# VectorE work of a three-phase graph kernel moved, split and interleaved, with its vector products halved by edge tiles

## Chip, cores and metric

The kernel runs on one core of one Trainium2 chip. The metric is device time in microseconds of one launch, the median of several runs.

## What is computed

A graph layer over 6250 nodes of 256 features and 206,250 edges, all float32. Nodes are normalised; a message-passing branch and a mixer branch are added to x; a mixture of two experts follows. Cut to what matters here:

```python
xn = _layernorm(x)
# message passing (node index "src" collects, "dst" is read)
ys, yv = xn_s @ w1_s * inv, einsum(xn_v, w1_v) * inv         # 64 scalars, 64 x 3 vectors a node
w = silu(silu(edge_attr_8 @ fc_w1) @ fc_w2) @ fc_w3           # wA, wB, wC, wD, 64 each, an edge
es, ev = ys[dst], yv[dst]
m0a = wA * es * sh0                       # scalar
m0b = wD * sum_d(ev * sh1) * INV_SQRT3    # the dot product
m1a = wB * es * sh1                       # 3 x 64, "raised"
m1b = wC * ev * sh0                       # 3 x 64, "vectors"
n = segment_sum(concat(m0a, m0b, m1a, m1b), src)              # 512 numbers a node
g = norm(n / sqrt(deg) @ w2 + own part)
# mixer, per node: 1536 numbers in 16 groups x (q, k, v) x 32
q, k = relu(q), relu(k)
att = v * sum_d(k) * q / (sum(v) + 1e-15)        # each a factor kap per node
f = proj(expmap0(att @ w_res * gam + b_res))     # = tanh(norm) / norm, clipped
x = x + g + f
x = x + experts(_layernorm(x))
```

## The kernel before

Four phases follow each other, each a block of five instruction streams that meet by semaphores.

**phase_sort** (0 to about 2150 us) makes a 262-number row per edge (256 weights, four of `sh`, source, destination) and scatters it into `sorted_d`, in buckets of 128 nodes. It has 101 steps of 16 tiles of 128 edges, `step` with eight places j. GpSimd issues 16 indirect DMAs a step (L535), each when its rows are made (`scaled`, on ScalarE for even places, on VectorE for odd ones, L623 and L626) and its addresses known (`places`, L599 to L611, where L611 waits until the older scatters have landed). Beside it, as `extra(j)`, other work is spread: node products, a convolution, and in 49 steps the mixer, one tile of 128 nodes a step, `mix(t, place, ahead)`, places 0 to 15 in its own step and 16 to 31 in the next. VectorE's part of the mixer is `keys_values` (L772 relu of the keys into `kr`, L773 the product `qv`), the sum L809, `factor` (L779 to L785 make `kap`, L787 makes `den`), three reciprocals of parts of `den` (L816, places 15, 17, 19), and `attention` (L794 to L800, place 21). ScalarE copies and squares, and takes roots (L973); TensorE transposes the result at place 25.

**phase_gather** (2150 to 4495 us) has 428 ring steps of four tiles of edges (512 edges, two windows of 256), `ring_steps`, with four buffers `k` of everything. For each step: SP loads the sorted rows into `pay[k]`; GpSimd gathers `y[k]` by four indirect DMAs (L1261), having waited for the loads, for the products of four steps ago to have read `y[k]`, and for ScalarE's dots; ScalarE makes twelve products for the dot (L1370) and evicts two windows (L1379); TensorE adds messages to nodes by one-hot matrices (L1431), after `msg_rdy`. VectorE's order in a step is written out:

```python
ring_steps(dve, finish, (dot1, 1), (sources, 0), (dot2, 1), (top, 0), (dot3, 1), (vectors, 0), (raised, 0))
```

The second number is a lag: the dot of step s-1 is finished during step s. `dot1` (L1317), `dot2` (L1322) and `dot3` (L1328, which sets `msg_rdy`) read PSUM banks; `sources` (L1280, twice) reads `lane_p` in PSUM; `top` (L1290, wA and wB at once, blocks 0 and 7 of the message), `vectors` (L1297) and `raised` (L1307, from block 7) have both inputs in SBUF. `part`, `mid` and `pay` lie in SBUF; `whole` and `ends` in PSUM. Each eight steps `finish` completes a tile of the mixer: SP loads it and x, VectorE scales and adds the bias (L1336), ScalarE squares, takes a root (L1398) and a tanh (L1401), each after a table load, VectorE clips, inverts (L1340 to L1347) and adds x (L1349), and SP stores it back to `mix_d`.

**phase_tail** has 49 tiles in a pipeline that is unrolled by lags, `tile_steps_unrolled`: transposes and products on TensorE, `node` (L1537), `added` (L1546), `inverse`, `moments`, `stats` and `normed` (L1567) on VectorE, squares and roots on ScalarE, one product on GpSimd (L1520). SP loads tile i of `mix_d` (x and mixer together) once the tile's transposes are done. **phase_experts** follows and isn't touched.

## Time and profile before

| | us |
|---|---|
| median of 3 runs | 5013.77 (5003.67 to 5024.12) |
| profiled execution | 5002.91, span 5000.7 |
| TensorE matmul busy | 4190.2 (84%) |
| VectorE busy | 3783.7 (76%) |
| ScalarE busy | 3314.5 (66%) |
| GpSimd busy | 3475.2 (69%) |
| DMA, mean | 159 GB/s |

Busy shares are averages over stages with different limits; the matmuls' ends are modelled. In a group of instructions the reader finds the line of the kernel, the engine, what is written and read, the count, the busy time, the mean length, and the idle time ahead of them with what ended it. In a timeline, each row is a start, a length and an instruction (or some merged, "x2"), with idle time in brackets; "issue" is time in which the engine waited for nothing that the profile shows.

### The profile page before, as it was taken

What the parts mean: (1) busy time and instruction counts of PE and PEld (TensorE: products, weight loads), DVE (VectorE), ACT (ScalarE), POOL (GpSimd) and SP (SyncE); (2) the same over time, 40 slices, a digit from 0 to 9 for tenths busy, and PEclk for the clock granted to TensorE, in tenths of its full rate; (3) what the DMA queues carried; (4) which work ended last, traced back from release to release, by engine and by line L of the source; (5) the groups of instructions that cost most, each with busy time, mean ns of one, the idle gap of its engine ahead of it and who ended that gap; (6) DMA issues with size and microseconds to landing.
All of it is one profiled execution on the core that took longest, in us unless ns stands there. A gap on an engine that the chain in (4) does not pass through costs nothing. (4 is left out here: it accounts for less than half of the span.)

```text
span 5000.7 us, 105247 instructions
## 1 busy us (share of the span) xinstructions
PE 4190.2 (84%) x16332; PEld 2299.5 (46%) x16333; DVE 3783.7 (76%) x8510; ACT 3314.5 (66%) x10451; POOL 3475.2 (69%) x3494
## 2 busy tenths in 40 slices
PE   4888989878888888758888888888888888888898
PEld 3666555566666666512222222222222222226566
DVE  8766666788889888858888788888887888878223
ACT  5454333377777777448878788788877888877221
POOL 4777777777777777767777777777777777762500
PEclk9999999999999999979999999999999999999999
DMA  4444444444444444357777777777777777763000
GB/s 135 138 155 155 153 150 149 139 137 134 133 134 134 133 134 133 116 158 206 208 206 206 204 205 203 203 210 207 207 205 204 207 207 203 208 170 109 30 17 26
DMA packets 511289, 796.29 MB, mean 159 GB/s; under 512 B 167271, under 2 KB 283879, under 8 KB 510956
## 3 DMA queue, kind: packets, MB, share of 16 engines
q1 hardware_dynamic: 351212, 351.88, 26.8%
q0 software_dynamic: 159744, 441.38, 25.8%
q14 instruction: 297, 2.43, 0.2%
q8 instruction: 36, 0.59, 0.1%
HBM read 524.47 MB, written 268.45 MB: 159 GB/s over the span
## 5 line engine op out<-in xcount | busy, mean ns | idle before, releaser
L1261 POOL DMA_INDIRECT region_c<-y_d,scratch x1712 | 1782.1, 1041 | 553.7 <-issue 416.9
L1431 PE MATMUL ring<-region_c,scratch 128*128 128x512 f32 x3424 | 1740.0, 631 | 364.4 <-DVE region_c L1328 363.8
L535 POOL DMA_INDIRECT sorted_d<-scratch x1616 | 1591.5, 985 | 549.6 <-issue 493.5
L1037 PE MATMUL ring<-scratch 128*128 128x256 f32 x3232 | 895.9, 401 | 249.8 <-DVE scratch L626 156.2
L1431 PEld LDWEIGHTS ring<-region_c,scratch 128*128 128x128 f32 x3424 | 591.8, 193 | 1009.6 <-issue 1009.6
L1370 ACT ACTIVATE bank<-region_c,scratch 128x64 f32<-128x64 f32 x3424 | 956.0, 302 | 23.3 <-DMA region_c<-y_d,scratch 23.0
L1037 PEld LDWEIGHTS ring<-scratch 128*128 128x128 f32 x3232 | 574.7, 192 | 518.7 <-DVE scratch L626 225.4
L1379 ACT ACTIVATE acc<-ring x857 | 503.5, 588 | 459.9 <-PE ring L1431 345.2
L1370 ACT ACTIVATE scratch<-region_c,scratch 128x64 f32<-128x64 f32 x1712 | 574.4, 336 | 5.8 <-issue 5.1
L1290 DVE TENSOR_TENSOR region_c<-region_c,scratch 128x512 f32<-128x512 f32 x428 | 296.4, 693 | 329.3 <-DMA region_c<-y_d,scratch 326.7
L1307 DVE TENSOR_TENSOR region_c<-region_c,scratch 128x768 f32<-128x768 f32 x428 | 420.0, 981 | 0.0
L1297 DVE TENSOR_TENSOR region_c<-region_c,scratch 128x768 f32<-128x768 f32 x428 | 406.6, 950 | 0.0
L1413 PEld LDWEIGHTS ring<-scratch 1*128 1x128 bf16 x860 | 78.0, 91 | 689.3 <-issue 668.5
L1280 DVE SCALAR_TENSOR_TENSOR scratch<-bank,scratch 128x256 f32<-128x256 f32 x856 | 370.2, 473 | 3.7 <-DMA scratch<-sorted_d 3.7
L869 ACT ACTIVATE scratch<-ring 128x512 f32<-128x512 f32 x201 | 120.0, 597 | 354.1 <-PE ring L1028 353.5
L1413 PE MATMUL ring<-scratch 1*128 1x512 bf16 x860 | 335.0, 390 | 20.4 <-DVE scratch L1268 20.4
L864 ACT ACTIVATE scratch<-ring 128x512 f32<-128x512 f32 x202 | 120.4, 596 | 289.4 <-PE ring L1023 280.5
L611 DVE TENSOR_SCALAR scratch<-scratch 128x8 uint32<-128x8 f32 x202 | 37.1, 184 | 322.6 <-DMA sorted_d<-scratch 320.4
L891 ACT ACTIVATE scratch<-ring,scratch 128x128 f32<-128x128 f32 x808 | 250.3, 364 | 16.1 <-PE ring L1037 15.7
L1317 DVE TENSOR_TENSOR scratch<-bank,scratch 128x256 f32<-128x256 f32 x428 | 178.6, 417 | 108.2 <-ACT bank L1370 107.6
L585 DVE TENSOR_TENSOR scratch<-bank,scratch 128x1024 bf16<-128x1024 f32 x202 | 245.4, 1215 | 0.0
L1023 PE MATMUL ring<-scratch 128*128 128x128 f32 x1616 | 229.0, 288 | 8.8 <-DMA scratch<-in_w_fc_dram 8.8
(306 smaller groups left out, 6385.8 us busy)
## 6 DMA issues: line engine op xcount, KB each, us to landing
scratch<-sorted_d SPq DMA_DIRECT2D x856, 262.0 KB, 3.5
region_c<-y_d,scratch POOLq DMA_INDIRECT x1712
sorted_d<-scratch POOLq DMA_INDIRECT x1616
region_c<-conv_d SPq DMA_DIRECT2D x49, 384.0 KB
conv_d<-acc SPq DMA_DIRECT2D x72, 256.0 KB, 2.4
scratch<-in_a_dram SPq DMA_DIRECT2D x101, 64.0 KB
y_d<-acc SPq DMA_DIRECT2D x49, 128.0 KB
sc_d<-acc SPq DMA_DIRECT2D x49, 128.0 KB
```

The lines of the kernel that those rows point to most:

```text
L535: pool.indirect_dma_start(e.sorted_d, bass.IndirectOffsetOnAxis(ap=idx[:, slot:slot + 1], axis=0), rows[:, slot], None).then_inc(put[slot] ...
L891: act.activation(r[:, k, 0::3], w[:, k, 0::2], ACT.Copy, scale=sh[h][:, 2 * q + k, 0:1])
L1037: mm = pe.matmul(bank_w[s][:, k * D:(k + 1) * D], h2T[h][:, q * P:(q + 1) * P], w3z[:, k], start=True, stop=True)
L1261: pool.indirect_dma_start(y[k][:, t], None, e.y_d, bass.IndirectOffsetOnAxis(ap=pay[k][:, t, DST:DST + 1].bitcast(U32), axis=0)).then_inc( ...
L1280: dve.scalar_tensor_tensor(out=hot[k][:, own_t], in0=lane_p.rearrange("p (o n) -> p o n", o=1).broadcast_to([P, 2, P]), scalar=col(lows, 2 ...
L1290: dve.tensor_tensor(blocks(k)[:, :, 0::7], y[k][:, :, 0:MUL].rearrange("p t (o u) -> p t o u", o=1).broadcast_to([P, TP, 2, MUL]), pay[k][ ...
L1297: dve.tensor_tensor(blocks(k)[:, :, 4:7], y[k][:, :, MUL:D].rearrange("p t (c u) -> p t c u", c=3), pay[k][:, :, 3 * MUL:D].rearrange("p t ...
L1307: dve.tensor_tensor(blocks(k)[:, :, 1:4], blocks(k)[:, :, 7:8].broadcast_to([P, TP, 3, MUL]), pay[k][:, :, SH + 1:SH + 4].rearrange("p t ( ...
L1370: last = act.activation(out, y[k][:, t, MUL * (c + 1):MUL * (c + 2)], ACT.Copy, scale=pay[k][:, t, SH + 1 + c:SH + 2 + c])
L1379: act.activation(e.acc[:, bass.ds(out, 2 * D)], e.ring[:, bass.ds(bank, 2 * D)], ACT.Copy).then_inc(evicted, 1)
L1413: return pe.matmul(bank, zeros[0:1, 0:P], zeros[0:1, :], start=True, stop=True)
L1431: mm = pe.matmul(e.ring[:, bass.ds(now, 512)], hot[k][:, t], msg[k][:, t], start=False, stop=(t % 2 == 1), skip_group_check=True)
```

## The change

Four things are edited together.

1. In the mixer of phase_sort, `kr` (relu of the keys) and `den` (v times kap plus 1e-15) are made by ScalarE, at its places 10 and 15, instead of VectorE. The reciprocals of `den` move to places 17, 19 and 21 and wait for ScalarE, `attention` to 22, ScalarE's square of it from 24 to 25.
2. In phase_gather, `top` is split: `factor` multiplies y by wB into `scaled`, in the free half of the PSUM bank of `whole`, and `raised` reads it there; `top` makes block 0 alone, later in the order.
3. `finish` keeps the load, L1336, the sum of squares (into `stat`) and the store. Root, tanh, clips and quotient are made for all tiles at once at the head of phase_tail; there `joined` adds the scaled mixer tile to x, which is loaded as a second transfer a tile.
4. `vectors` and `raised` work on two of the four edge tiles each, and their halves are interleaved. The new order is:

```python
ring_steps(dve, finish, (dot1, 1), (sources, 0), (dot2, 1), (factor, 0), (dot3, 1), (vectors(0), 0),
           (raised(0), 0), (top, 0), (vectors(1), 0), (raised(1), 0))
```

The diff, without declarations, counters and ScalarE's and VectorE's head of the tail:

```diff
@@ -769,7 +771,6 @@
                 free(dve, att_rdy, t)
-                mark(dve.tensor_scalar(kr, qkv[:, :, 1], 0.0, None, ALU.max))
                 mark(dve.scalar_tensor_tensor(out=qv, in0=qkv[:, :, 0], scalar=0.0, in1=qkv[:, :, 2], op0=ALU.max,
...
@@ -777,23 +778,19 @@
                 mark(dve.tensor_scalar(r2, r2, MIN_NORM, None, ALU.max))
+                dve.wait_ge(mv, LINKS * t + 3)
+                mark(dve.reciprocal(r2, r2))
                 dve.wait_ge(mv, LINKS * t + 4)
-                mark(dve.reciprocal(r2, r2))
+                mark(dve.tensor_scalar(r2, r2, ATANH_MAXN, 1.0, ALU.mult, ALU.min))
                 dve.wait_ge(mv, LINKS * t + 5)
-                mark(dve.tensor_scalar(r2, r2, ATANH_MAXN, 1.0, ALU.mult, ALU.min))
-                dve.wait_ge(mv, LINKS * t + 6)
                 mark(dve.tensor_tensor(kap, r2[:, 0:1], r2[:, 1:2], ALU.min))
-                dve.wait_ge(mv, LINKS * t + 7)
-                mark(dve.tensor_scalar(den, qkv[:, :, 2], kap, MIN_NORM, ALU.mult, ALU.add))
-                dve.wait_ge(mv, LINKS * t + 8)
-                dve.sem_inc(cat_used, 1)
             def attention(t):
-                dve.wait_ge(mv, LINKS * t + 11)
+                dve.wait_ge(mv, LINKS * t + 9)
                 mark(dve.scalar_tensor_tensor(out=qv, in0=qv, scalar=kap, in1=den, op0=ALU.mult, op1=ALU.mult))
                 mark(dve.tensor_scalar(ks, ks, kap, kap, ALU.mult, ALU.mult))
-                dve.wait_ge(mv, LINKS * t + 13)
+                dve.wait_ge(mv, LINKS * t + 11)
                 free(dve, t_done, t)
...
@@ -805,16 +802,17 @@
                 if place == 11:
-                    dve.wait_ge(mv, LINKS * t + 1)
+                    dve.wait_ge(mix_a, 2 * t + 1)
                     mark(dve.tensor_reduce(ks, kr, AX.X, ALU.add))
                 if place == 13:
                     factor(t)
-                if place in (15, 17, 19):
-
-                    n = (place - 15) // 2
+                if place in (17, 19, 21):
+
+                    n = (place - 17) // 2
+                    dve.wait_ge(mix_a, 2 * t + 2)
                     part = den[:, (0, 6, 11)[n]:(6, 11, GROUPS)[n]]
                     mark(dve.reciprocal(part, part))
-                if place == 21:
+                if place == 22:
                     attention(t)
...
@@ -959,7 +957,8 @@
                     if n == 0:
-                        free(act, cat_used, t)
+                        free(act, mv, LINKS * (t - 1) + 1)
+                        free(act, mix_a, 2 * t)
                     act.activation(cat[:, at:at + w], bank[:, 0:w], ACT.Copy).then_inc(m_out, 1)
...
@@ -967,6 +966,12 @@
                     square(1).then_inc(m_sq, 1)
+                if place == 10:
+                    free(act, mv, LINKS * (t - 1) + 2)
+                    act.activation(kr, qkv[:, :, 1], ACT.Relu).then_inc(mix_a, 1)
+                if place == 15:
+                    act.wait_ge(mv, LINKS * t + 6)
+                    act.activation(den, qkv[:, :, 2], ACT.Identity, scale=kap, bias=tiny).then_inc(mix_a, 1)
                 if place == 11:
...
@@ -1187,7 +1192,8 @@
     ends = [e.banks[TP + 1 + k % 2][:, :].rearrange("p (t c u) -> p t c u", t=TP, c=2) for k in range(TP)]
-    whole = e.banks[TP + 3][:, 0:TP * MUL].rearrange("p (t u) -> p t u", t=TP)
+    whole, scaled = (e.banks[TP + 3][:, h * TP * MUL:(h + 1) * TP * MUL].rearrange("p (t u) -> p t u", t=TP)
+                     for h in range(2))
     big = Arena(e.C, 2 * NP)
...
@@ -1254,7 +1258,7 @@
                 pool.wait_ge(pay_ld[k], 32 * it + 32)
-                free(pool, prod, 3 * (s + 1 - TP) - 1)
+                free(pool, prod, 6 * (s + 1 - TP) - 1)
                 free(pool, dot_rdy, s + 1 - TP)
...
@@ -1283,32 +1287,43 @@
                                              op0=ALU.add, op1=ALU.is_equal).then_inc(hot_rdy, 1)
-            def top(it, k):
+            def factor(it, k):
                 for t in range(TP):
                     dve.wait_ge(y_in[k][t], PUT + 16 * it + 16)
-                dve.tensor_tensor(blocks(k)[:, :, 0::7],
-                                  y[k][:, :, 0:MUL].rearrange("p t (o u) -> p t o u", o=1).broadcast_to([P, TP, 2, MUL]),
-                                  pay[k][:, :, 0:2 * MUL].rearrange("p t (x u) -> p t x u", x=2),
-                                  ALU.mult).then_inc(prod, 1)
-
-            def vectors(it, k):
-
-                dve.tensor_tensor(blocks(k)[:, :, 4:7],
-                                  y[k][:, :, MUL:D].rearrange("p t (c u) -> p t c u", c=3),
-                                  pay[k][:, :, 3 * MUL:D].rearrange("p t (o u) -> p t o u", o=1
-                                                                    ).broadcast_to([P, TP, 3, MUL]),
-                                  ALU.mult).then_inc(prod, 1)
-
-            def raised(it, k):
-
-                s = TP * it + k
-                dve.wait_ge(prod, 3 * s + 1)
-                dve.tensor_tensor(blocks(k)[:, :, 1:4],
-                                  blocks(k)[:, :, 7:8].broadcast_to([P, TP, 3, MUL]),
-                                  pay[k][:, :, SH + 1:SH + 4].rearrange("p t (c o) -> p t c o", o=1
-                                                                        ).broadcast_to([P, TP, 3, MUL]),
-                                  ALU.mult).then_inc(prod, 1)
+                dve.tensor_tensor(scaled, y[k][:, :, 0:MUL], pay[k][:, :, MUL:2 * MUL], ALU.mult).then_inc(prod, 1)
+
+            def top(it, k):
+
+                dve.tensor_tensor(blocks(k)[:, :, 0], y[k][:, :, 0:MUL], pay[k][:, :, 0:MUL], ALU.mult
+                                  ).then_inc(prod, 1)
+
+            def vectors(h):
+
+                ht = slice(2 * h, 2 * h + 2)
+
+                def product(it, k):
+                    dve.tensor_tensor(blocks(k)[:, ht, 4:7],
+                                      y[k][:, ht, MUL:D].rearrange("p t (c u) -> p t c u", c=3),
+                                      pay[k][:, ht, 3 * MUL:D].rearrange("p t (o u) -> p t o u", o=1
+                                                                         ).broadcast_to([P, 2, 3, MUL]),
+                                      ALU.mult).then_inc(prod, 1)
+                return product
+
+            def raised(h):
+
+                ht = slice(2 * h, 2 * h + 2)
+
+                def product(it, k):
+                    s = TP * it + k
+                    dve.wait_ge(prod, 6 * s + 1)
+                    dve.tensor_tensor(blocks(k)[:, ht, 1:4],
+                                      scaled[:, ht].rearrange("p t (o u) -> p t o u", o=1
+                                                              ).broadcast_to([P, 2, 3, MUL]),
+                                      pay[k][:, ht, SH + 1:SH + 4].rearrange("p t (c o) -> p t c o", o=1
+                                                                             ).broadcast_to([P, 2, 3, MUL]),
+                                      ALU.mult).then_inc(prod, 1)
+                return product
             def dot1(it, k):
...
@@ -1324,7 +1339,7 @@
                 dve.wait_ge(own, 2 * s + 2)
-                dve.wait_ge(prod, 3 * s + 3)
+                dve.wait_ge(prod, 6 * s + 6)
                 dve.tensor_tensor(blocks(k)[:, :, 7], whole, pay[k][:, :, 2 * MUL:3 * MUL], ALU.mult
...
@@ -1332,29 +1347,17 @@
                 if g == 0:
-                    dve.wait_ge(fin_ld, 32 * u + 32)
+                    dve.wait_ge(ft_ld, 16 * u + 16)
                     dve.scalar_tensor_tensor(out=mix_t, in0=mix_t, scalar=col(gam, u), in1=bres, op0=ALU.mult,
-                                             op1=ALU.add).then_inc(fin, 1)
-                if g == 2:
-                    dve.wait_ge(fin_n, 2 * u + 1)
-                    dve.tensor_scalar(far, far, MIN_NORM, None, ALU.max).then_inc(fin, 1)
-                    dve.wait_ge(fin, FIN * u + 2)
-                    dve.reciprocal(near, far).then_inc(fin, 1)
-                if g == 4:
-                    dve.wait_ge(fin_n, 2 * u + 2)
-                    dve.tensor_scalar(bent, bent, MAXN, None, ALU.min).then_inc(fin, 1)
-                    dve.wait_ge(fin, FIN * u + 4)
-                    dve.tensor_tensor(near, near, bent, ALU.mult).then_inc(fin, 1)
-                    dve.wait_ge(fin, FIN * u + 5)
-                    dve.scalar_tensor_tensor(out=mix_t, in0=mix_t, scalar=near, in1=x_t, op0=ALU.mult, op1=ALU.add
-                                             ).then_inc(xm_rdy, 1)
+                                             op1=ALU.add).then_inc(ft, 1)
             dve.wait_ge(gam_a, 1)
             link = linker(dve, gam_v)
             link(dve.tensor_scalar(o2, o2, MIN_NORM, None, ALU.max))
             link(dve.reciprocal(gam, o2))
             link(dve.tensor_scalar(gam, gam, ATANH_MAXN, 1.0, ALU.mult, ALU.min))
-            ring_steps(dve, finish, (dot1, 1), (sources, 0), (dot2, 1), (top, 0), (dot3, 1), (vectors, 0), (raised, 0))
+            ring_steps(dve, finish, (dot1, 1), (sources, 0), (dot2, 1), (factor, 0), (dot3, 1), (vectors(0), 0),
+                       (raised(0), 0), (top, 0), (vectors(1), 0), (raised(1), 0))
         @block.scalar
...
@@ -1392,13 +1395,9 @@
                 if g == 1:
-                    act.wait_ge(fin, FIN * u + 1)
-                    act.activation(junk, mix_t, ACT.Square, accum_out=near).then_inc(fin_s, 1)
-                    act.wait_ge(fin_s, u + 1)
-                    act.activation(far, near, ACT.Sqrt).then_inc(fin_n, 1)
-                if g == 3:
-                    act.wait_ge(fin, FIN * u + 2)
-                    act.activation(bent, far, ACT.Tanh).then_inc(fin_n, 1)
+                    act.wait_ge(ft, u + 1)
+                    free(act, ft_sq, u)
+                    act.activation(junk, mix_t, ACT.Square, accum_out=col(nf2, u)).then_inc(ft_sq, 1)
             act.activation(o2, o2, ACT.Sqrt).then_inc(gam_a, 1)
...
@@ -1500,13 +1501,14 @@
                 free(sp, x1, 2 * (i + 1 - NX))
-                sp.dma_start(raw(e, i), e.mix_d[i * P:(i + 1) * P, :]).then_inc(x_ld[i % NX], 16)
+                sp.dma_start(raw(e, i), io["x"][i * P:(i + 1) * P, :]).then_inc(x_ld[i % NX], 16)
+                sp.dma_start(mixed[:, i % NX], e.mix_d[i * P:(i + 1) * P, :]).then_inc(x_ld[i % NX], 16)
                 if i + G7 < NT:
                     load_own(i + G7)
             for k in range(G7):
                 sp.wait_ge(own_ld[k], OWN0 + 16 * (NT // G7))
             for k in range(NX):
-                sp.wait_ge(x_ld[k], X0 + 16 * len(range(k, NT, NX)))
+                sp.wait_ge(x_ld[k], X0 + 32 * len(range(k, NT, NX)))
         @block.gpsimd
...
@@ -1540,12 +1548,17 @@
                 dve.wait_ge(gm, i + 1)
-                dve.wait_ge(x_ld[i % NX], X0 + 16 * (i // NX + 1))
+                dve.wait_ge(xm, i + 1)
                 for h, part in enumerate((slice(0, MUL), slice(MUL, D))):
                     x = raw(e, i)[:, part]
                     dve.scalar_tensor_tensor(out=x, in0=made(e, i)[:, part], scalar=norm[:, i, h:h + 1], in1=x,
                                              op0=ALU.mult, op1=ALU.add).then_inc(x1, 1)
+            def joined(i):
+                dve.wait_ge(x_ld[i % NX], X0 + 32 * (i // NX + 1))
+                dve.scalar_tensor_tensor(out=raw(e, i), in0=mixed[:, i % NX], scalar=col(dl, i), in1=raw(e, i),
+                                         op0=ALU.mult, op1=ALU.add).then_inc(xm, 1)
+
             def inverse(i):
...
@@ -1567,7 +1580,7 @@
                                   ).then_inc(x2, 1)
-            tile_steps_unrolled((node, 2), (added, 5), (inverse, 4), (moments, 7), (stats, 6), (spread, 8), (normed, 9))
+            tile_steps_unrolled((node, 2), (added, 5), (joined, 4), (inverse, 4), (moments, 7), (stats, 6), (spread, 8), (normed, 9))
             dve.wait_ge(summed, NT)
```

## Rows read from the trace of the kernel before

**Rows 1.** Busy time by window: us and instructions per engine, clock, DMA share, GB/s
```profile
core 0: us, PE busy (x) PEld busy (x) DVE busy (x) ACT busy (x) POOL busy (x), PEclk, DMA share, GB/s
...
110.00:900.00 790.00, 696.01 (x3692) 492.36 (x3693) 527.34 (x1379) 350.16 (x1074) 600.17 (x624) 0.98 0.45 149
...
1000.00:1990.00 990.00, 820.55 (x5077) 656.02 (x5076) 876.44 (x2066) 752.41 (x2064) 757.07 (x756) 0.98 0.41 134
...
2160.00:4540.00 2380.00, 2009.90 (x4486) 692.97 (x4486) 1910.44 (x3800) 1875.89 (x6390) 1790.53 (x1727) 0.97 0.71 202
4540.00:4580.00 40.00, 40.00 (x291) 29.07 (x288) 37.72 (x147) 36.04 (x163) 11.47 (x18) 1.00 0.41 120
```

**Rows 2.** Costliest groups, whole span: busy us, mean ns, idle before, releaser
```profile
L1261 POOL DMA_INDIRECT region_c<-y_d,scratch x1712 | 1782.1, 1041 | 553.7 <-issue 416.9
...
L1290 DVE TENSOR_TENSOR region_c<-region_c,scratch 128x512 f32<-128x512 f32 x428 | 296.4, 693 | 329.3 <-DMA region_c<-y_d,scratch 326.7
L1307 DVE TENSOR_TENSOR region_c<-region_c,scratch 128x768 f32<-128x768 f32 x428 | 420.0, 981 | 0.0
L1297 DVE TENSOR_TENSOR region_c<-region_c,scratch 128x768 f32<-128x768 f32 x428 | 406.6, 950 | 0.0
```

**Rows 3.** Groups of instructions by line, 2600 to 4100 us
```profile
L1261 POOL DMA_INDIRECT region_c<-y_d,scratch x1107 | 1150.4, 1039 | 350.7 <-issue 269.7 <-DVE region_c L1307 51.0 <-DMA scratch<-sorted_d 15.6
...
L1290 DVE TENSOR_TENSOR region_c<-region_c,scratch 128x512 f32<-128x512 f32 x276 | 191.1, 692 | 191.1 <-DMA region_c<-y_d,scratch 189.3
...
L1328 DVE TENSOR_TENSOR region_c<-bank,scratch 128x256 f32<-128x256 f32 x276 | 115.4, 418 | 0.0
...
L1398 ACT ACT_TABLE_LOAD x35 | 44.9, 1283 | 0.6
```

**Rows 4.** The gathers' line: least, median and greatest length in ns
```profile
L1261 POOL DMA_INDIRECT region_c<-y_d,scratch x1107: 940/946/2567, 2599.0 to 4098.8; - x185
```

**Rows 5.** Timeline, three places where a gather and a VectorE instruction overlap
```profile
3006.18 0.68 DVE L1290 TENSOR_TENSOR region_c<-region_c,scratch 128x512 f32<-128x512 f32 x1
...
3006.52 1.16 POOL L1261 DMA_INDIRECT region_c<-y_d,scratch  x1 [0.30 <-issue]
...
4455.88 0.42 DVE L1328 TENSOR_TENSOR region_c<-bank,scratch 128x256 f32<-128x256 f32 x1
4455.95 0.94 POOL L1261 DMA_INDIRECT region_c<-y_d,scratch  x1 [0.30 <-issue]
...
4457.08 0.95 DVE L1307 TENSOR_TENSOR region_c<-region_c,scratch 128x768 f32<-128x768 f32 x1
4457.19 1.66 POOL L1261 DMA_INDIRECT region_c<-y_d,scratch  x1 [0.30 <-DMA scratch<-sorted_d]
```

**Rows 6.** Timeline, VectorE: products of one step, and dot2 two steps on
```profile
3000.41 0.69 DVE L1290 TENSOR_TENSOR region_c<-region_c,scratch 128x512 f32<-128x512 f32 x1 [0.78 <-DMA region_c<-y_d,scratch]
...
3010.37 0.42 DVE L1322 TENSOR_TENSOR bank<-bank,scratch 128x256 f32<-128x256 f32 x1
```

**Rows 7.** Timeline, sort stage beside the mixer: VectorE and GpSimd
```profile
1505.76 0.69 DVE L773 SCALAR_TENSOR_TENSOR region_c<-region_c 128x512 f32<-128x512 f32 x1
...
1510.28 0.17 DVE L611 TENSOR_SCALAR scratch<-scratch 128x8 uint32<-128x8 f32 x1 [1.45 <-DMA sorted_d<-scratch]
...
1505.85 1.43 POOL L535 DMA_INDIRECT sorted_d<-scratch  x1 [0.30 <-DVE scratch L626]
```

**Rows 8.** Timeline, VectorE in the tail: steady, and near its end
```profile
4556.17 0.63 DVE L1567 TENSOR_SCALAR acc<-acc,scratch 128x256 f32<-128x256 f32 x1
4556.73 0.47 DVE L1537 SCALAR_TENSOR_TENSOR acc<-ring,scratch 128x256 f32<-128x256 f32 x1
...
4558.39 0.63 DVE L1567 TENSOR_SCALAR acc<-acc,scratch 128x256 f32<-128x256 f32 x1
...
4615.89 0.39 DVE L1567 TENSOR_SCALAR acc<-acc,scratch 128x256 f32<-128x256 f32 x1
```

**Rows 9.** Timeline, head of the tail: the weights' wait
```profile
4511.91 0.43 DVE L1530 TENSOR_SCALAR scratch<-scratch 128x512 f32<-128x512 f32 x1 [10.22 <-DMA scratch<-in_w_node_dram]
```

57 lines of the change are left out of this document (34 added, 23 removed).

## The prediction

> **What bounds the kernel now.** I read the span by stage first: busy time by window [rows 1]. The reader is to see that before 4540 us no engine is full over a stage, and that GpSimd (POOL) does one thing all the way: an indirect DMA after the other, scatters (L535) in the sort, gathers (L1261) behind it. Then the costliest groups [rows 2] and the same for 2600 to 4100 us [rows 3]: 1107 gathers are busy for 1150.4 us with 350.7 idle before them, together the whole 1500. That is 1.355 us a gather, and 5.42 for a ring step of four. Behind every gather lie 0.30 us, whatever goes on [rows 5]; 0.30 x 1107 = 332 of the 350.7. POOL so waits under 19 us in 1500 for anybody: it is the pace of the gathering stage.
>
> What can shrink is the length of a gather: 940 ns at least, median 946, longest 2567 [rows 4], mean 1041 [rows 2]. (1041 - 946) x 1712 = **163 us** is stretch. The timeline shows what stretches [rows 5]. L1290 runs from 3006.18 to 3006.86; the gather begun at 3006.52 ends at 3007.68, 0.82 behind it. L1307 runs from 4457.08 to 4458.03; the gather of 4457.19 ends at 4458.85, again 0.82 behind. L1290, L1297 and L1307 have both inputs in SBUF. Beside L1328, with one input in PSUM, the gather of 4455.95 takes 0.94. So a gather that meets a VectorE instruction with two SBUF inputs waits for its end and needs 0.82 more; alone it needs 0.95, so the first 0.13 are harmless, and an instruction of length d catches over w = d - 0.13.
>
> The Trainium skill (SBUF - State Buffer, Who interferes with whom) says that a VectorE instruction with two SBUF inputs contends with a GpSimd instruction that reads SBUF, and the loser blocks until the other's end; by that rule, the trace agrees. The same section infers the opposite of descriptor generation: `tensor_tensor` takes only the read interface, and generation needs the write interface. By that the products would stretch no gather; rows 5 speak against it, and it is the fourth rival.
>
> **Gathering loop, products.** The price of being caught goes with w squared over 2 (chance to fall in, times the mean rest). Before: d = 0.69, 0.95, 0.98 [rows 2], w = 0.56, 0.82, 0.85, sum 0.157 + 0.336 + 0.361 = 0.854. After: 512 elements cost 0.693 and 768 cost 0.950, 1.0 ns an element on a base of 0.18 [rows 2]; so `factor` and `top` (256) 0.44 each, a half of `vectors` (384) 0.565. `raised` now reads `scaled` in PSUM and one SBUF tile, as L1328 does, and drops out. Sum: 2 x 0.31²/2 + 2 x 0.44²/2 = 0.290, or 0.34 of before. 163 x 0.34 = 55 stay: **-108 us**; a step becomes 5.42 - 0.25 = 5.17. Ends: nothing stays, -163; or half the effect, -54, since places in this ring aren't random (L1290 is released by the landing of gathers, 189 us of waits [rows 3]).
>
> What VectorE pays: one behind the other, instructions start 0.07 sooner than durations say (L1567 at 4556.17 lasts 0.63, L1537 starts at 4556.73) [rows 8]. Old products 2.62 - 3 x 0.07 = 2.41; new 2 x 0.44 + 4 x 0.56 - 6 x 0.07 = 2.70, +0.29 a step. VectorE is busy 1910 of 2380 us [rows 1], 4.4 a step, so 4.7 in 5.17: hidden by POOL. No row has a half of `raised`; L1328 (0.418, PSUM) against 0.44 for the same size says that PSUM is no dearer [rows 3]. Bounds 0.50 to 0.60, of no weight while hidden; without the cover +0.29 x 428 = +124.
>
> A second loop is near: products(k), dot3(k-1), two windows on TensorE, eviction and dot(k+1) on ScalarE, dot1, `sources`, dot2, products(k+2). L1290 starts at 3000.41, L1322 at 3010.37 [rows 6]; with its 0.42 - 0.07 products(k+2) could start at 3010.72, 10.31 us for two steps, 5.15 each. Only `factor` (0.44) instead of L1290 (0.69) now stands ahead of dot3: 10.06, 5.03 each, still below 5.17.
>
> **The finish moved out of the loop.** ScalarE loses two table loads a tile (1283 ns; L1398 is shown, L1401 has the other) [rows 3], VectorE five instructions, SP one of three transfers. POOL waited for none of them: 0 us. What hides them is POOL's pace; with it gone it would be a gain, in the second loop.
>
> **Sort stage.** While the mixer runs, a scatter takes 757.07/756 = 1.001; ahead of it 600.17/624 = 0.962 [rows 1]: 0.039 x 756 = 30 us of stretch. One place shows [rows 7]: L773 (two SBUF inputs, 1505.76 to 1506.45) and the scatter of 1505.85, 1.43 long. L772 and L787 leave VectorE for ScalarE, so L773 would start 0.33 sooner and catch 0.14 instead of 0.47; but attention now comes one place later, which pushes L773 back by about as much. I take half, **-15 us**; ends -30 and +10. New waits: L809 waits for ScalarE's relu with the placing (L599 to L611) queued behind; L611 had 1.45 idle ahead of it [rows 7], which covers a late relu. The reciprocals wait for ScalarE's `den`, with `scaled` (which feeds the scatters) behind them. TensorE's transposes wait for the later attention, with its next row products behind. ScalarE is busy 752 of 990 us [rows 1], so 5 us of a tile's 21 are free, and it gets two instructions of 512 elements (0.69 on VectorE, L773). Cover gone: about 1 us a tile, +49.
>
> **Tail.** A tile takes 2.22 us, L1567 at 4556.17 and 4558.39 [rows 8], and VectorE is busy 37.72 of 40 [rows 1], idle 0.12 of a tile. `joined` adds a product of 256 elements, 0.47 as L1537 has it, 0.40 from start to start: (0.40 - 0.12) x 49 = **+14 us**. Ends: L1567 takes 0.63 in the steady stretch and 0.39 at the end [rows 8], 0.24 more when something is in its way; if `joined` and the additions get this as well, (0.40 + 2 x 0.24) x 49 = +43; if the shift frees L1567, 14 - 12 = +2. The bulk root, tanh and four small links come ahead of L1530, which waited 10.2 us for its weights [rows 9]; two table loads (2.6) and six links of under 0.5 make under 6: hidden, else +5. The root's table comes back once: **+1**. The extra load joins SP's queue in front of the next own rows, at a DMA share of 0.41 [rows 1]: hidden by the four tiles between load and use.
>
> **Sum.** -108 - 15 + 14 + 1 = -108. The profiled execution took 5002.9 (span 5000.7), which gives 4895; the median of the runs lies 10.9 above it, at 5013.8, so **4906**.
>
> **Rivals.** (1) The second loop takes over. For: 5.03 and 5.17 are 3% apart, and the waits for landings can't all be made up. Against: it also loses the table loads. If it holds the step so that half of the 108 goes: 5013.8 - 54 - 15 + 15 = 4960. Here belongs that the change doesn't do what it says, `raised` catching from PSUM too: four halves, sum 0.096 + 0.387 = 0.48, ratio 0.57, -70, 4944. (2) The shorter ones dodge. `factor` begins where L1290 did, 0.25 shorter, and a gather caught for 0.21 as that of 3006.52 is free. If 15 of the 163 stay: 4866. (3) **Slower**: the ring locks badly. Four instructions catch instead of three; if in each step one gather is caught in full by `factor` (0.31) and one by a half of `vectors` (0.44), the stretch is 0.75 a step against 163/428 = 0.38: +0.37 x 428 = +158, with the tail +173, 5187. It decides from 0.42 us of stretch a step on. For it: places aren't random. Against: lengths that catch fall from 2.62 to 2.01 a step, the longest from 0.98 to 0.565. (4) **No change**: stretch comes with descriptor writing, as the inference has it, whatever VectorE does; only the tail counts, +15, 5029.
>
> **Chances.** Forecast 0.55, (1) 0.22, (2) 0.13, (3) 0.05, (4) 0.05. Range 4835 to 4980: above, half the gather gain, none in the sort, a tail of +20; below, case (2) with -30 in the sort and +2 in the tail. A measurement here can tell about 0.5% (25 us) from no change. Of (1), 0.03 lies within that: faster 0.87, same 0.07 (with part of (4)), slower 0.06.
>
> **What would show it.** Right: L1261 near 0.98 on the mean (1.041 before) with its 0.30 behind each; a ring step of 5.17; L535 near 0.98 beside the mixer; 2.5 us a tile in the tail. Wrong: long gathers ending 0.82 behind `factor` and the halves as often as before (3), or behind `raised` (1); POOL idle beyond 0.30 for VectorE, ScalarE or a load (1); scatters waiting for ScalarE's or VectorE's rows; long gathers beside nothing (4).

## The result, and the profile after

The changed kernel takes 4971.1 us (median of four runs, 4968.1 to 4972.0) beside 5014.4 us for the kernel before: ratio 0.9913, 95% interval 0.9898 to 0.9927. It is 43 us faster where 108 were forecast. The profiled execution has a span of 4970.2 us (5000.7 before).

The stages, read off the first and last instruction of each in the two traces: the last scatter starts at 2122.8 us instead of 2143.2 (20 earlier, 15 forecast). From the first to the last gather it takes 2295 us instead of 2323 (28 less, **108 forecast**). The tail, from its first weight product to the last `normed`, takes 129.4 instead of 112.5 (17 more, 15 forecast). So one term is far off.

The costliest groups over the whole span (count | busy us, mean ns | idle before, releaser), beside [rows 2]:

```profile
L1265 POOL DMA_INDIRECT region_c<-y_d,scratch x1712 | 1668.9, 975 | 639.2 <-issue 426.2
...
L1306 DVE TENSOR_TENSOR region_c<-region_c,scratch 128x384 f32<-128x384 f32 x856 | 468.8, 548 | 0.0
L1320 DVE TENSOR_TENSOR region_c<-bank,scratch 128x384 f32<-128x384 f32 x856 | 468.7, 548 | 0.0
...
L1294 DVE TENSOR_TENSOR bank<-region_c,scratch 128x256 f32<-128x256 f32 x428 | 184.7, 432 | 271.3 <-DMA region_c<-y_d,scratch 271.0
```

A gather has a mean of 975 ns (1041 before, 978 forecast): the stretch fell by 1782.1 - 1668.9 = 113 us, what the forecast took off. But the idle time before the gathers rose from 553.7 to 639.2, by 85.5 us, and the forecast had nothing there. 113 - 85 = 28. The reader is to see that the work got shorter and the waits took the time: POOL was no longer what set the pace.

The gathers from 2600 to 4100 us, and what their idle time ended with (us, times), beside [rows 3, 4]:

```profile
L1265 POOL DMA_INDIRECT region_c<-y_d,scratch x1118: 941/949/1502, 2599.4 to 4099.9; - x187
...
  issue: 277.6, 890
  DVE region_c L1320: 76.4, 87
  DVE region_c L1306: 26.9, 65
```

L1320 is `raised`. It looks as if the gathers waited for it, but it only ended closest before them. The first gather of step s waits for the products of step s-4, done some 10 us earlier (median 10.3), and for its pay load. One place of the timeline shows which (start us, length us, in brackets the idle time before):

```profile
2973.64 0.42 DVE L1332 TENSOR_TENSOR scratch<-bank,scratch 128x256 f32<-128x256 f32 x1 [2.43 <-ACT bank L1373]
...
2975.43 0.42 DVE L1343 TENSOR_TENSOR region_c<-bank,scratch 128x256 f32<-128x256 f32 x1
...
2976.66 4.66 SPq L1238 DMA_DIRECT2D scratch<-sorted_d  x3
...
2980.02 0.95 POOL L1265 DMA_INDIRECT region_c<-y_d,scratch  x1 [0.31 <-issue]
2982.78 0.95 POOL L1265 DMA_INDIRECT region_c<-y_d,scratch  x1 [1.81 <-DVE region_c L1320]
```

dot3 (L1343) of step 152 ends at 2975.85. That frees a pay buffer; SyncE issues the load of step 156 from 2976.66 on; the first gather of step 156 starts at 2982.78 with 1.81 us idle ahead of it, 6.9 us behind dot3. And dot3 was late, because dot1 (L1332) had waited 2.43 us for ScalarE's dots. ScalarE a few us earlier:

```profile
2964.37 0.60 ACT L1382 ACTIVATE acc<-ring  x1 [0.64 <-issue]
2970.19 0.60 ACT L1382 ACTIVATE acc<-ring  x1 [5.22 <-PE ring L1430]
```

5.22 us of nothing between two evictions. The same stretch by line, with ScalarE's sequencer (ACTq; count, lengths in ns, first and last start in us):

```profile
L129 ACTq COMPARE_BRANCH  x1: 45/45/45, 2964.4 to 2964.4; - x1
L129 ACTq FUSED_REGOPS  x1: 78/78/78, 2966.9 to 2966.9; - x1
...
L1382 ACTq FUSED_REGOPS  x2: 60/60/60, 2964.3 to 2968.3; - x2
...
L1368 ACTq FUSED_REGOPS  x1: 43/43/43, 2970.2 to 2970.2; - x1
```

L129 is the line of the ring loop, eight steps a turn. Between the branch (2964.4) and the next instruction (2966.9) lie 2.5 us, and between the eviction's registers (2968.3) and the next (2970.2) 1.9 more, in which ScalarE's sequencer shows nothing. Sorting the steps by their place in a turn shows what that does. This is the mean idle time in ns before the first gather of a step, over steps 24 to 399, by s modulo 8, from the gathers' records:

```
                          0     1     2     3     4     5     6     7
before                  350   442   336   308   319   305   304   305
after                   500   333   461   408  1673   305   306   410
```

Of the 85 us, (1.67 - 0.32) x 53 turns = 72 at most (64 by the records of all 428 steps) stand ahead of the fifth step of a turn: the stop makes the turn's first dot3 late, and the load four steps on hangs on that dot3. ScalarE stood still behind the branch in the kernel before as well (median 3.2 us), but there the gathers did not wait for it.

The sort stage from 1000 to 1990 us, and the tail (timeline of VectorE, beside [rows 8]):

```profile
L536 POOL DMA_INDIRECT sorted_d<-scratch x774 | 753.0, 973 | 238.3 <-issue 213.3 <-ACT scratch L879 12.5 <-DVE scratch L627 7.8
```

```profile
4520.70 0.47 DVE L1545 SCALAR_TENSOR_TENSOR acc<-ring,scratch 128x256 f32<-128x256 f32 x1
4521.10 0.98 DVE L1554 SCALAR_TENSOR_TENSOR acc<-acc,scratch 128x64 f32<-128x64 f32 x2
4522.00 0.47 DVE L1559 SCALAR_TENSOR_TENSOR acc<-scratch,stat,acc 128x256 f32<-128x256 f32 x1
...
4522.93 0.39 DVE L1580 TENSOR_SCALAR acc<-acc,scratch 128x256 f32<-128x256 f32 x1
4523.24 0.47 DVE L1545 SCALAR_TENSOR_TENSOR acc<-ring,scratch 128x256 f32<-128x256 f32 x1
```

A scatter beside the mixer takes 0.973 instead of 1.001 us. A tile of the tail takes 2.54 us instead of 2.22.

### The profile page after: what moved, and what is told of

It is laid out like the page before. It is cut to its first block and busy times, and to the rows that moved or that the text cites. A ratio compares the mean times of both kernels' runs of the same rounds, so it can differ in the third digit from the quotient of the medians.

```text
span 4970.2 us, 105953 instructions
## 1 busy us (share of the span) xinstructions
PE 4241.5 (85%) x16332; PEld 2309.7 (46%) x16333; DVE 3783.1 (76%) x9505; ACT 3243.4 (65%) x10357; POOL 3341.9 (67%) x3494
## 3 DMA queue, kind: packets, MB, share of 16 engines
q14 instruction: 301, 2.46, 0.2%
## 5 line engine op out<-in xcount | busy, mean ns | idle before, releaser
L1265 POOL DMA_INDIRECT region_c<-y_d,scratch x1712 | 1668.9, 975 | 639.2 <-issue 426.2
L1430 PE MATMUL ring<-region_c,scratch 128*128 128x512 f32 x3424 | 1769.6, 641 | 311.0 <-DVE region_c L1343 307.8
L536 POOL DMA_INDIRECT sorted_d<-scratch x1616 | 1570.0, 972 | 550.7 <-issue 498.2
L1042 PE MATMUL ring<-scratch 128*128 128x256 f32 x3232 | 880.6, 398 | 191.2 <-DVE scratch L627 104.9
L1306 DVE TENSOR_TENSOR region_c<-region_c,scratch 128x384 f32<-128x384 f32 x856 | 468.8, 548 | 0.0
L1320 DVE TENSOR_TENSOR region_c<-bank,scratch 128x384 f32<-128x384 f32 x856 | 468.7, 548 | 0.0
L1294 DVE TENSOR_TENSOR bank<-region_c,scratch 128x256 f32<-128x256 f32 x428 | 184.7, 432 | 271.3 <-DMA region_c<-y_d,scratch 271.0
L1332 DVE TENSOR_TENSOR scratch<-bank,scratch 128x256 f32<-128x256 f32 x428 | 177.2, 414 | 124.3 <-ACT bank L1373 123.6
```

The costliest lines, as they stand in the source:

```text
L536: pool.indirect_dma_start(e.sorted_d, bass.IndirectOffsetOnAxis(ap=idx[:, slot:slot + 1], axis=0), rows[:, slot], None).then_inc(put[slot] ...
L1042: mm = pe.matmul(bank_w[s][:, k * D:(k + 1) * D], h2T[h][:, q * P:(q + 1) * P], w3z[:, k], start=True, stop=True)
L1265: pool.indirect_dma_start(y[k][:, t], None, e.y_d, bass.IndirectOffsetOnAxis(ap=pay[k][:, t, DST:DST + 1].bitcast(U32), axis=0)).then_inc( ...
L1306: dve.tensor_tensor(blocks(k)[:, ht, 4:7], y[k][:, ht, MUL:D].rearrange("p t (c u) -> p t c u", c=3), pay[k][:, ht, 3 * MUL:D].rearrange(" ...
L1320: dve.tensor_tensor(blocks(k)[:, ht, 1:4], scaled[:, ht].rearrange("p t (o u) -> p t o u", o=1).broadcast_to([P, 2, 3, MUL]), pay[k][:, ht ...
L1430: mm = pe.matmul(e.ring[:, bass.ds(now, 512)], hot[k][:, t], msg[k][:, t], start=False, stop=(t % 2 == 1), skip_group_check=True)
```

## The experiments

Each kernel was timed against the kernel before on its own chip, with a median of four runs (ten for the one without the halving). Gather stage (first to last gather), mean gather and idle are those of its profiled execution. Chips differ: the kernel before took 4995 to 5024 us on the five of these experiments. So kernels of different chips are compared here by their ratios or by the gather stages of their traces, and not by their times. The kernel after was measured three times, the third time as the padded kernel below:

```
kernel after, three pairs      ratio    gather stage, us
the result                     0.9913   2295
again, second chip             0.9895   2286
padded, third chip             0.9905   2284
```

**dot3 ahead of factor.**

```diff
-(dot1, 1), (sources, 0), (dot2, 1), (factor, 0), (dot3, 1), (vectors(0), 0),
+(dot1, 1), (sources, 0), (dot2, 1), (dot3, 1), (factor, 0), (vectors(0), 0),
```

> The kernel after with one change: in VectorE's order dot3 of the step before stands ahead of factor, so it no longer waits behind factor for the landing of this step's y. The pay load waits for dot3, and so do TensorE's windows. Theory A (load loop: after a group's last dot3 a pay load of some 6.5 us, then four gathers, then a landing of about 3 us, and the next dot3 stands behind that landing; it makes the first gather of a group start late): dot3 comes earlier by the wait for landing, the gathers' idle falls from 0.37 of mean towards 0.30 each, the step from 5.37 to between 5.1 and 5.2, 4971 becomes about 4870 to 4900. Theory B (the second loop: dot3, windows on TensorE, eviction and dot on ScalarE, dot1): the same sign, as dot3 leads that loop too, about 4880 to 4920. Theory C (DMA transfers are at what they can give beside each other, 205 GB/s in both kernels): no change, 4960 to 4980.

Measured: 4945.5, ratio 0.9911 [0.9884, 0.9937], the ratio of the kernel after. The gather stage took 2278 us, with shorter gathers (962 ns) and no less idle time (644.6 us). Dot3 came 4.54 us behind the last in the quick steps, but 8.05 at the turn, and the fifth step's first gather idled 2.46 us instead of 1.67. So the edit helped between the turns and the stop took it back: both A and B expected more.

**Without the halving.**

```diff
-ring_steps(..., (dot3, 1), (vectors(0), 0), (raised(0), 0), (top, 0), (vectors(1), 0), (raised(1), 0))
+ring_steps(..., (dot3, 1), (vectors, 0), (raised, 0), (top, 0))
```

> The kernel after without the halving: vectors and raised whole, one behind the other, top behind them; the other three changes stay. By the law of the catch (an instruction with two SBUF inputs and of length d catches gathers over d - 0.13 us) the lengths are 0.44, 0.95, 0.44, w squared over 2 is 0.048 + 0.336 + 0.048 = 0.432 against 0.290 with halves and 0.854 before: stretch 82 us instead of 55, a gather 0.994 on the mean instead of 0.975 to 0.978. If the length of a gather sets the step, this is 27 us slower than the kernel after: 4998. If something else sets it (theories A, B, C), the stretch is taken out of idle time and the time is within 10 us of 4971; and VectorE has two instructions less (2 x 0.11 us a step), which by theory A or B may give 10 to 40 us back: 4930 to 4975.

Measured: 4980.2, ratio 0.9969 [0.9955, 0.9983].

```profile
L1265 POOL DMA_INDIRECT region_c<-y_d,scratch x1712 | 1722.9, 1006 | 608.8 <-issue 421.6
```

The stretch is (1.006 - 0.946) x 1712 = 103 us, with halves 50: 53 more, where 27 were expected. Part of it was taken out of idle time (608.8 against 639.2), so that the gather stage is 24 to 35 us longer (2319 against 2284 to 2295). The ratios say 28 to 37 us (0.9969 against 0.9895 to 0.9913). The 27 us of the first case came about, as a larger stretch less some idle time.

**Eight pay buffers.**

```diff
-    pay = [ar.take(TP, ROW) for _ in range(TP)]
+    pay = Ring(pay_a, pay_b)                      # by the parity of the turn of four
-                free(sp, msg_rdy, s + 1 - TP)
+                free(sp, msg_rdy, s + 1 - 2 * TP)
```

> The kernel after with eight pay buffers instead of four, so that the load of step s waits for dot3 of step s-8 instead of s-4; nothing else is new (small tables share partitions of one tile to make room). Theory A (load loop): the first gather of a group no longer waits for its load, its gap falls from 0.54 to about 0.33, gathers idle 0.30 each, step 1.28 x 4 = 5.1 to 5.15, time about 4870 (4850 to 4900). Theory B (second loop): the step stays at 5.37, within 10 us of 4971, and the gathers wait for something else in the same amount. Theory C (DMA transfers): no change either, or up to 20 us slower as loads and landings meet more often.

Measured: 4870.6, ratio 0.9759 [0.9732, 0.9786].

```profile
L1283 POOL DMA_INDIRECT region_c<-y_d,scratch x1712 | 1683.6, 983 | 532.9 <-issue 458.5
...
2600.00:4100.00 1500.00, 1351.48 (x2907) 458.00 (x2908) 1296.65 (x3238) 1160.71 (x4150) 1145.74 (x1163) 0.97 0.73 213
```

Idle fell from 639.2 to 532.9, which is 0.311 a gather, nearly the 0.305 that is always there. The gather stage took 2204 us, 80 to 91 less than in the kernel after. By the ratios (0.9759 against 0.9895 to 0.9913) some 68 to 77 us are gained; that the time is the forecast 4870 is in part the chip's doing. Theory A holds: the gathers waited for their loads. Theory C falls, since the DMA engines then moved 213 GB/s where they had moved 205 in the kernel after. ScalarE still stood still at the turns; it reached nobody.

**Half of each load.**

```diff
                 for h in range(2):
+                    if h and not (isinstance(it, int) and it == 0):
+                        sp.sem_inc(pay_ld[k], 16)
+                        continue
```

> The kernel after with the second half of each step's pay load left out behind the first ring round (two of four edge tiles keep old rows; the semaphore is raised all the same), so half of the edges are computed with wrong rows. The load is shorter and the DMA traffic of the gathering stage falls by some 40 percent. Theory A: loads land about 2 to 3 us earlier, step 5.1 to 5.2, time 4870 to 4900. Theory C (DMA): landings get shorter as well, the same or more, 4850 to 4890. Theory B (second loop on VectorE, TensorE and ScalarE): no change, 4960 to 4980.

Measured: 4862.9, ratio 0.9746 [0.9717, 0.9774]. Idle is 533.6, gather 978. The gather stage took 2195 us. A shorter load does what an earlier one does, as A expects; B falls as the bound of this kernel.

**The kernel after again**, on a second chip.

> The kernel after as it is, on the same chip and in the same rounds as the next ones, so that they can be compared with it. Every theory: 4971 give or take what chips differ by (before was 5014 beside it and 4995 beside the first four experiments).

Measured: 4960.8 beside 5013.6, ratio 0.9895 [0.9879, 0.9912].

**Eight pay buffers in the kernel before.**

```diff
# before.py
-                free(sp, msg_rdy, s + 1 - TP)
+                free(sp, msg_rdy, s + 1 - 2 * TP)
```

> The kernel before with eight pay buffers instead of four and nothing of the change. In before POOL's idle time over the whole was 553.7 us in 1712 gathers, of which 1712 x 0.305 = 522 stand behind every gather whatever goes on. Theory A (the load loop was level with POOL's pace before the change, and only became the bound when the gathers got shorter): at most the other 32 us go, 10 to 32 faster than before, far from the 100 that the same edit gave behind the change. If eight buffers give some 100 us here too, then they do something else than take away a wait of the first gather, and theory A falls.

Measured: 5058.6, ratio 1.0081 [1.0065, 1.0098]: slower, by under 1%.

```profile
L1279 POOL DMA_INDIRECT region_c<-y_d,scratch x1712 | 1855.9, 1084 | 533.3 <-issue 419.8
```

Idle fell by 20 us, inside the 32 expected at most, but the gathers got longer, 1084 ns instead of 1041, or 74 us. No instruction of VectorE is longer than before; gathers and products meet at other places. The expectation had no row for that. Taking away a wait shifts the phase of the ring, and the price of being caught hangs on the phase: so I read it, from the gathers' length alone.

**The products' change alone**: factor, top and the halves in the kernel before; mixer and finish as they were.

```diff
# before.py
-ring_steps(dve, finish, ..., (dot2, 1), (top, 0), (dot3, 1), (vectors, 0), (raised, 0))
+ring_steps(dve, finish, ..., (dot2, 1), (factor, 0), (dot3, 1), (vectors(0), 0),
+           (raised(0), 0), (top, 0), (vectors(1), 0), (raised(1), 0))
```

> The kernel before with the change to the gathering loop's products alone (factor, top, halves of vectors and of raised, their order); mixer and finish stay as in before. It prices the other parts by difference. By the stage boundaries of the two traces: gathering stage some 28 us shorter if the finish in the loop costs nothing (what the prediction said of it), sort and tail as in before: about 28 faster than before. If the finish's five instructions on VectorE and two table loads on ScalarE (2.6 us in every eight steps) make the load loop later, less than that, down to 0: the finish would then have been worth up to 28 us in the loop.

Measured: 4927.5, ratio 0.9825 [0.9809, 0.9841]; 33 us *faster* than the whole change on the same chip.

```profile
L1262 POOL DMA_INDIRECT region_c<-y_d,scratch x1712 | 1673.1, 977 | 584.4 <-issue 422.7
```

The gather stage took 2244.5 us, 78 less than before instead of 28. So something in the mixer's or the finish's part takes 41 to 51 us in a stage with which the mixer has nothing to do.

**A shorter turn for ScalarE.**

```diff
-            ring_steps(act, finish, (older, 1), (dot, 0), (newer, 1))
+            ring_steps_short(act, finish, (older, 1), (dot, 0), (newer, 1))   # four steps a turn
```

> The kernel after with ScalarE's loop over the ring cut to four steps a turn instead of eight (150 instructions a turn instead of 298); the other engines keep eight. In the trace of after ScalarE stands still for 2.6 to 3.4 us (4.0 in the trace with dot3 first) between its loop's branch and the next instruction, once in eight steps, where the other engines take 0.1 to 0.23 us; behind it VectorE's dot1, dot3 and so a pay load are late, and the first gather of the next group waits 1.3 to 1.9 us more. Theory D (it is the length of the code of a turn that makes the branch cost this, and this stop feeds the load loop): the stop goes to some 0.2 us, the first gathers' mean gap falls from 0.54 by some 0.1 to 0.2 us, 30 to 80 us faster than after: 4890 to 4940. If the stop comes with every branch, whatever the length, there are twice as many: 20 to 60 us slower, 4990 to 5030. If the stop goes and the time stays within 10 us, it doesn't feed the load loop.

(The kernel squares each tile of the finish twice on ScalarE, once in each of its two short turns.)

Measured: 4898.5, ratio 0.9767 [0.9751, 0.9784], 62 us faster than the kernel after beside it. ScalarE's sequencer, 2600 to 4100 us (L158 is the line of its short loop):

```profile
L158 ACTq COMPARE_BRANCH  x72: 45/45/45, 2619.7 to 4097.7; - x72
L158 ACTq FUSED_REGOPS  x72: 78/78/78, 2620.0 to 4097.9; - x72
```

0.2 to 0.3 us from the branch to the next, and twice the branches cost less than half. The first gather of the fifth step idles 0.32 us instead of 1.68. The stop hangs on the code of a turn, and it fed the load loop. (In the built program the short turn has 152 instructions.)

**Padding with empty instructions.**

```diff
+            for _ in range(64):
+                act.nop(nofuse=True)
             ring_steps(act, finish, (older, 1), (dot, 0), (newer, 1))
```

> The kernel after with 64 empty instructions on ScalarE ahead of its ring loop, nothing else; they only move the loop's place in ScalarE's code. In the trace of after ScalarE stands still twice at a turn: 2.7 us behind the branch, and 1.6 us more at the thirteenth sequencer instruction behind it, right ahead of the first eviction (0.12 us at the same place in before and in the run with the products alone). Theory E (the second stop is a boundary in ScalarE's code that falls there, moved to this place because the finish took instructions out of the code; it comes with alignment and not with what is computed): with the padding the second stop goes, the first gather of every eighth step waits about 0.56 us as with the products alone, not 1.68, 30 to 60 us faster than after's 4961: 4900 to 4930. If the later time of after in this stage comes from the finish's own work or its transfers, padding changes nothing: 4950 to 4970.

Measured: 4951.4, ratio 0.9905 [0.9888, 0.9921], as the kernel after, and not the 4900 to 4930 of theory E. The empty instructions aren't in the built program, whose ScalarE code has the same 3117 instructions. So this is the kernel after a third time, and tells nothing of theory E.

**The finish back in the loop**: the products' change, the mixer's change, and the finish of before.

```diff
# after.py, finish on VectorE as in before.py
+                if g == 2:
+                    dve.wait_ge(fin_n, 2 * u + 1)
+                    dve.tensor_scalar(far, far, MIN_NORM, None, ALU.max).then_inc(fin, 1)
...
```

> The kernel after with the finish back in the gathering loop as in before (x added, norm's root and tanh in the loop, tail as in before); the mixer's and the products' changes stay. By the stage boundaries: tail 16 us shorter than after; gathering stage as with the products alone, 2244 instead of 2286 to 2295 us, if theory E holds (its code lies as in before) or if the moved finish itself is what costs; the sort as in after. 4961 - 16 - 41 = 4904. If the products alone were faster for another reason (the mixer), 4945.

Measured: 4947.0, ratio 0.9889 [0.9872, 0.9905], not 4904. The tail went back to 113.6 us as expected. The gather stage stayed at 2297. So the finish's own work isn't what costs there, and the expectation's step from it to 2244 us was wrong. Against the products alone only the mixer's change is new, and the mixer is over before the first gather.

**Eight buffers and dot3 first**: the two edits above together.

> The eight pay buffers with dot3 ahead of factor as well. With the loads out of the way POOL sets the pace (idle 0.311 on the mean), so only the length of a gather is left: 0.962 on the mean with this order and four buffers against 0.975, and 0.983 with eight buffers in the old order. If the order carries over, 0.97 or less: 1712 x 0.013 to 0.02 = 20 to 35 us faster than 4871, 4835 to 4850. If the ring locks to another phase with eight buffers, anything between 4850 and 4890.

Measured: 4843.4, ratio 0.9687 [0.9671, 0.9703]; a gather 966 ns, idle 532.8, as forecast. The gather stage is 30 us shorter than with eight buffers alone (2173 against 2204).

**`scaled` in SBUF**, with eight buffers.

```diff
-    whole, scaled = (e.banks[TP + 3][:, ...] for h in range(2))
+    scaled = big.take(TP, MUL)
```

> The eight pay buffers with scaled in SBUF instead of PSUM, so that both halves of raised have two SBUF inputs; lengths and order are unchanged. The law of the catch (only an instruction with two SBUF inputs catches, over w = d - 0.13 us, at a price of w squared over 2): 2 x 0.42 squared over 2 = 0.18 is added to 0.29, the stretch (0.983 - 0.946) x 1712 = 63 us grows to about 100, gathers 1.005 on the mean, and long gathers stand beside raised, where the kernel with scaled in PSUM has none: 4871 + 35 = 4905. If PSUM or SBUF makes no difference to POOL, 4865 to 4880.

Measured: 4967.5, ratio 0.9936 [0.9919, 0.9952] against 0.9759 for the same kernel with `scaled` in PSUM; the gather stage is 87 us longer (2291 against 2204). Nothing else differs, and `raised` is no longer than it was (0.55). In the timeline L1338 is `raised`:

```profile
L1283 POOL DMA_INDIRECT region_c<-y_d,scratch x1712 | 1770.2, 1034 | 533.5 <-issue 449.4
...
2278.74 0.55 DVE L1338 TENSOR_TENSOR region_c<-region_c,scratch 128x384 f32<-128x384 f32 x1
...
2278.80 1.29 POOL L1283 DMA_INDIRECT region_c<-y_d,scratch  x1 [0.30 <-issue]
```

The gather begun beside it ends at 2280.09, 0.80 behind the end of `raised`. From 2250 to 4300 us 92 long gathers (over 1.1 us) end so behind `raised`, with 88 us of stretch; in the kernel after there are none. The sign is the law's; its size isn't: (1.034 - 0.983) x 1712 = 87 us where 35 were expected.

The Trainium skill (SBUF - State Buffer, Who interferes with whom) has the rule that an instruction of VectorE with two SBUF inputs contends with a GpSimd instruction that reads SBUF; this run agrees with it (the gather of 2278.80 ends 0.80 us behind `raised`), and speaks against the same section's inference that such products leave descriptor generation alone.

**ScalarE's loop moved in its code.** In the built programs ScalarE's instructions can be counted up to the loop's body. The second stop lies 13 instructions behind its start in the kernel after, 10 behind with the finish back:

```
                      body starts at   instructions   second stop
before, products alone          1803            302   behind the first eviction, among the dots
after                           1811            298   at 1811 + 13 = 1824
finish back                     1814            302   at 1814 + 10 = 1824
```

In all turns of the kernel after between 2250 and 4150 us the second stop lies at this place, 1.1 to 2.3 us long (median 1.7), and with the finish back at the other. The place in the code is the same, 1824, whatever stands there. So the change moved the loop by eight instructions, and the stop from behind the turn's first eviction to just ahead of it. Two runs move the loop by increments of a semaphore that nobody reads:

```diff
+            for _ in range(32):          # 8 in the second
+                act.sem_inc(moved, 1)
             ring_steps(act, finish, (older, 1), (dot, 0), (newer, 1))
```

> The kernel after with 32 semaphore increments on ScalarE ahead of its ring loop, on a semaphore that nobody reads; this time they stay in the program: the loop's body starts at instruction 1843 of ScalarE's code instead of 1811. ScalarE's second stop stood 13 instructions behind the loop's start in after (1811 + 13 = 1824), 10 behind it with the finish back (1814 + 10 = 1824), both times right ahead of the first eviction, and behind the eviction and some dots in before and in the products alone (start at 1803). Theory E (a boundary in the code at 1824): now it lies ahead of the loop, and nothing stands still between the branch's own stop and the first eviction. The first gather of every eighth step waits some 0.56 us instead of 1.68, gathering stage 2245 instead of 2286 to 2295 us, 4961 - 41 = 4920 (4905 to 4935). Otherwise 4950 to 4975.

Measured: 4895.2, ratio 0.9796 [0.9779, 0.9812] against 0.9895 to 0.9913: 50 to 58 us faster than the kernel after. The gather stage took 2229 us, 55 to 66 less.

> The reverse: the kernel before with the products' change alone, 4927, with eight such increments on ScalarE, which put its ring loop at instruction 1811, where after has it. Nothing that is computed or waited for differs. Theory E: the stop falls right ahead of the first eviction as in after, the first gather of every eighth step waits about 1.6 us instead of 0.56, and the run is 35 to 50 us slower: 4965 to 4980. If the mixer's and the finish's work are what cost after its gain, 4925 to 4932.

Measured: 4972.1, ratio 0.9950 [0.9934, 0.9967] against 0.9825 for the products alone; the gather stage is 46 us longer (2291 against 2244.5). ScalarE's sequencer, 2600 to 4100 us, in the first and in the second:

```profile
L129 ACTq COMPARE_BRANCH  x36: 45/45/45, 2603.2 to 4058.6; - x36
L129 ACTq FUSED_REGOPS  x36: 78/78/78, 2603.5 to 4058.9; - x36
```

```profile
L129 ACTq COMPARE_BRANCH  x35: 45/45/45, 2638.5 to 4099.3; - x35
L129 ACTq FUSED_REGOPS  x34: 78/78/78, 2640.9 to 4059.3; - x34
```

```
first gather's idle, ns   0     1     2     3     4     5     6     7
products alone          417   355   467   341   558   309   388   322
products, moved 8       583   318   396   360  1702   310   343   330
after, moved 32         480   419   333   346   324   331   338   324
```

Eight increments give the products alone the kernel after's 1.7 us and its gather stage. Thirty-two take it away. More came than expected, since the stop behind the branch went too (0.24 us from the start of the branch to the start of the next, not 2.4 or more).

The traces also show what ScalarE stood still for. The DMA queues from 2600 to 4100 us (packets, MB, share), in the kernel after and in the one moved by 32:

```profile
q1 hardware_dynamic: 90484, 159.03, 39.3%
q0 software_dynamic: 53655, 146.57, 31.0%
q14 instruction: 174, 1.43, 0.3%
```

```profile
q1 hardware_dynamic: 93386, 164.16, 39.9%
q0 software_dynamic: 55345, 151.20, 32.2%
```

The queue that brings instructions moves 174 packets of 8192 bytes in the kernel after, five in each turn of eight steps, and nothing where the loop is moved by 32. It moves 169 to 185 in every kernel whose turn has the stops, the kernel before among them, and none with the short turn or in the three moved kernels below. In the turn shown above one such packet ends at 2965.78, between the branch and the next instruction (2966.9), and one at 2969.03, between the eviction's registers and the next (2970.2). In each of 44 turns a packet ends inside the first stop, and the next instruction follows 0.8 to 1.2 us behind it; the second stop has one in 40 of the 44, 1.1 to 1.2 us ahead of the next. So ScalarE waited for its own code.

**Do the causes add up?** The finish back, eight buffers, dot3 first:

> What the runs point to: the kernel after with the finish back in the gathering loop (tail 16 us shorter), eight pay buffers, and dot3 ahead of factor. POOL sets the pace with eight buffers (idle 0.311), so the finish and the stops should cost nothing in the loop: 4843 - 16 = 4827 (4815 to 4845). If the finish's own work moves the places of VectorE's instructions against the gathers, up to 20 us to either side.

Measured: 4901.2, ratio 0.9809 [0.9793, 0.9826], 74 above the forecast. The first gathers of two of eight steps idled 1.30 and 0.53 us; VectorE's dot1 waited 149 us of 1500 for ScalarE. It looks as if with both code stops and two table loads a turn the second loop, through ScalarE, had become the bound; the second of the next three runs tests it.

The last three move ScalarE's loop by 32 increments: in the eight buffers with dot3 first, in the kernel just told, and in the kernel before.

> Eight pay buffers and dot3 ahead of factor (4843), with ScalarE's ring loop moved to instruction 1843 by 32 semaphore increments as in the last runs, where ScalarE's stops at the turn went to 0.24 us. POOL sets the pace here with an idle time of 0.311 a gather, 0.305 of which is always there: only 1712 x 0.006 = 10 us are left to gain, besides what the phase does to the length of a gather (0.966 now, 0.945 at least: 36 us). 4835, between 4800 and 4860.

Measured: 4837.0, ratio 0.9633 [0.9614, 0.9653]. It is the fastest of all. A gather takes 961 ns, the stage 2166 us.

> The finish back in the loop with eight buffers and dot3 first, 4901 instead of the forecast 4827, with the loop moved in the same way. In that run POOL's first gather waited 1.30 and 0.53 us in two of eight steps, and ScalarE stood still up to 7 us at a turn, so two code stops and the finish's two table loads together made the second loop late (dots on ScalarE, dot1 of VectorE, 149 us of waits for ScalarE in 1500). With both stops gone: 0.040 us of a gather's idle time come back, 1712 x 0.04 = 68 us, 4833 (4815 to 4850). If the finish's own instructions and table loads are what costs, 4885 to 4905.

Measured: 4848.4, ratio 0.9656 [0.9636, 0.9675].

```profile
L1285 POOL DMA_INDIRECT region_c<-y_d,scratch x1712 | 1676.4, 979 | 533.7 <-issue 463.5
```

All first gathers idle 0.305: the stops were the cause. The finish still costs 31 us in this stage (2197 against 2166) by longer gathers (979 against 961 ns), and saves 16 in the tail.

> The kernel before with its loop moved to instruction 1835 in the same way and nothing else. Its stop behind the branch (3.1 us) and the second one behind the first eviction should go. Its gathers idle 0.323 on the mean against 0.305: at most 1712 x 0.018 = 31 us, so 4965 to 5000 beside a before of 5000. If it gains 60 us or more, as the kernel after did, the stops cost before as much as after, and the loads were as near in before as behind the change.

Measured: 4979.0, ratio 0.9910 [0.9886, 0.9934], 45 us faster than before on this chip, as much as the change itself brought.

```profile
L1261 POOL DMA_INDIRECT region_c<-y_d,scratch x1712 | 1759.6, 1028 | 550.8 <-issue 412.9
```

Its idle time is that of before (550.8 against 553.7): in the kernel before the stops did not reach POOL as a wait. The gathers are 13 ns shorter, 22 us in 1712; the gather stage took 26 us less (2297 against 2323), the whole span 19 (4981.8 against 5000.7). The other 26 of the 45 us can't be placed: on this chip the kernel before took 5023.7 us, 9 to 29 more than on the other chips, and no trace of it was kept there.

## Why the prediction was right or wrong

**What bounds.** "POOL waits under 19 us in 1500 for anybody: it is the pace" was true of before: eight buffers and the moved loop took 20 and 3 us off its idle time. What was missed is how near the next bound lay, and the rows shown did not say it: 15.6 us of idle time end with a pay load [rows 3], but in 46 waits, 44 of which are the usual 0.30 us. It stands in the distance from dot3 to the gather. Over steps 24 to 399 of the kernel before, the first gather of step s starts 7.4 us (median) behind dot3 of step s-4; in the kernel after, the 100 first gathers that had stood idle for more than 0.5 us start 6.9 us behind it. So the loads had some 0.4 us to spare. Their loop goes over four steps, and four steps made 0.25 us shorter each ask for 1.0: an estimate, but one that the trace of the kernel before allowed.

**Gathering loop, products: the step that failed**, by the idle time that it left out. Its first half held: mean 975 against 978, 113 us of stretch gone against 108. The second half, "a step becomes 5.17", did not; it was 5.37. The rival for this, the second loop, was priced at 5.03 by way of dot3, TensorE and ScalarE. It has ScalarE's dots and dot3 in it, but the loop that bound ends in the pay load, 6.9 us from dot3 to gather, which the prediction nowhere priced; eight pay buffers took 106 us of idle time away. And it took a turn of eight steps as eight equal ones. Its number for the case, 4960 with half of the gain gone, is 11 us from the result, by a mechanism that is its neighbour and not the same; so close a number is luck. With ScalarE's loop moved in both kernels, the gather stage is 68 us shorter than before (2229 against 2297): of 89 us less stretch, 22 still went into idle time. With the stops in both kernels the stage gained 28 of the forecast 108 us, without them 68; of the 40 still missing, 22 are idle time and the rest is stretch that the moved kernel before didn't have (140 us instead of 163).

**Finish moved out: 0 us.** Its work cost and gave nothing in the stage of this kernel (2297 with it, 2284 to 2295 without); with eight buffers, dot3 first and the loop moved it cost 31 us. The working counted instructions for their durations alone. That the edits take instructions out of ScalarE's program and put some in, and so move a loop by eight places, wasn't thought of; it was worth 41 to 51 us in the stage, and 46 when eight increments alone did it.

**The law of the catch.** PSUM for `raised` and short instructions work as argued: without PSUM the stage is 87 us longer, without halves 24 to 35. The price, w squared over 2, took the places as random. It gave 55 us of stretch (50 measured), but 82 where 103 came (whole products) and 100 where 151 came (`scaled` in SBUF), and for the same products of before 163, 236 (eight buffers) and 140 (moved) were measured. It puts these variants of the products in the right order; it doesn't size them to better than a factor of 1.5.

**Second rival (shorter ones dodge), third (a bad lock), fourth (no change).** None came. Gathers of over 1.1 us still end 0.8 us behind `factor`, `top` and `vectors` (139 in the kernel after, 318 before); the fourth is excluded by the run with `scaled` in SBUF. A bad lock exists, as eight buffers in the kernel before show (+74 us), but not here.

**Sort stage: -15.** 20 in this pair. Over all profiles the last scatter starts at 2116 us with the mixer's change (15 of them, 2111 to 2123) and at 2146 without (5, 2143 to 2150): 31 us, the far end, -30. The half taken for attention's later place was caution, and the rows show nothing of it. None of the new waits cost what was bounded at +49.

**Tail: +14 and root +1.** 17 measured, but not by the forecast's working. A tile grew by 0.32 us, not 0.28. `joined` costs 0.40 from start to start, as said, and the idle time ahead of the small reciprocal went (-0.20 from the statistics' start to its own). L1580 is 0.24 shorter, as the lower end had it, but the pair of additions grew from 0.60 to 0.98: two shifts against each other, of which the forecast took neither and its lower end one.

**Sum.** -28 - 20 + 17 = -31 between the profiles (5000.7 to 4970.2); the forecast was -108. The range, 4835 to 4980, held 4971 near its upper end, which was drawn out to half of the gather gain gone. That a part would go was said; that it goes into waits for the loads, with all of the stretch saved, was not.

## What to carry to other kernels

Before an engine that is the bound is made faster, ask of each thing it waits for how long it is there already, and measure it as a distance, from what frees the buffer to the instruction that uses it: 7.4 us here, where a gather that waited had 6.9. The releaser that a row names doesn't say it, since it is only what ended last before the instruction. Look at one turn of a loop, not at the mean step: sort the gaps by their place in the turn. And count an engine's instructions in a loop's body and ahead of it; when an unrelated edit changes another stage, compare branch and next instruction in its sequencer's records.

## What the runs showed of the hardware

ScalarE, with a ring loop of 298 to 302 instructions a turn that starts at instruction 1803, 1811 or 1814 of its program, stood still behind the loop's branch for 2.4 to 4.4 us (medians of the runs 2.7 to 3.5), and at instruction 1824 for 0.6 to 2.5 us more (medians 1.5 to 1.7). In the kernel after both ended 0.8 to 1.2 us behind the end of an 8192-byte packet of the instruction queue, which moved five of them a turn. VectorE (185 instructions a turn), SyncE (111) and TensorE (243) took 0.1 to 0.23 us from branch to next. Stops and packets were gone when the same loop started at 1835, 1843 or 1846, and when a turn had 152 instructions and started at 1813 (no packet from 2600 to 4100 us). The traces of the kernels that stop have one more such case in them: the last steps of the ring run in a second loop of 295 instructions, from 2107 on in the kernel before and from 2111 on in the kernel after, and there ScalarE's next instruction follows 0.25 us behind the branch.

The Trainium skill (Advanced Engine Details and Errata, Sequencer and Instruction Queues) gives the engines other than TensorE an instruction cache with lines of 256 instructions and room for two. With an edge at 1824, by that rule, the next ones are at 2080 and 2336. The runs agree: the bodies that stop at every turn would touch three lines, and those of 295 to 302 instructions that don't stop would touch two. Read ahead of the change, this rule and the body's 302 instructions would have pointed to the stop, though not to its price.

What stays open: how much of a gather's length can be had by the phase alone (961 to 1084 ns were seen with a least of 940), and the 26 of the 45 us of the moved kernel before that no trace shows. That the boundary lies at 1824 was worked out from the stop's place in two kernels and held in the five that were moved; it wasn't read from an address, and no run looked for the ones at 2080 and 2336. That a turn fetches code, the packets show; why five packets is open.
